# Constant matmuls into an unused bank where TensorE idles outside attention

### What is the reference?

```python
x = x + 0.5 * ffn(ln(x))            # 256 -> 1024 -> relu -> 256
x = x + scan(ln(x))                 # u, v projections, convolution, h = a*h + b*v, gate, projection, ln
x = x + 0.5 * ffn(ln(x))
x = x + 0.5 * slots(ln(x))          # q: 16 slots; experts: silu(h W1) * silu(h Wg) W2; tokens attend to the slots
x = x + attn(ln(x))                 # 16 heads of 16, 4096 x 4096 scores a head
x = x + 0.5 * slots(ln(x))          # the same weights again
```

### What was edited?

`keep_busy(bank, n)` issues n matmuls, each 128 x 128 (the identity) by 128 x 256 of one weight matrix in float32, into a PSUM bank that the program doesn't read at that time. Nothing reads what they write. They are issued at the entry of `scan_layer`, of the second `ffn`, of the second `pool_pairs`, of both `cross` and of `project`; in the scan's last steps and after them; between the small products at the start of the first `pool_pairs`; between scores and probabilities in both `pool_pairs`; and in the tail of both `experts`. That is 171 matmuls in one execution. The scan's first wait now covers all 21 of the weight loads instead of two, and its last steps wait for the last projections to be evacuated before bank 2 is written.

```diff
--- before.py
+++ after.py
@@ -152,6 +152,11 @@
                                            r[:, ds(k, 1)], ALU.subtract, ALU.mult)
         return last
 
+    def keep_busy(bank, n):
+
+        for _ in range(n):
+            nc.tensor.matmul(ps[:, bank, 0:D], ident[:, :], dW["d_Wq"][:, 0, :], start=True, stop=True)
+
     def transposes(nchunk):
 
         for k in range(KD):
@@ -280,7 +285,11 @@
                                                  start=(f == 0), stop=(f == KF - 1))
                     i.then_inc(sem("down_done"), 1)
 
+                if inst:
+                    keep_busy(7, 10)
                 turn(0, 0)
+                if inst:
+                    keep_busy(7, 10)
                 if inst == 0:
                     pe.wait_ge(sem("w1_loaded"), 16)
                     pe.wait_ge(sem("w2_loaded"), 16)
@@ -469,7 +478,8 @@
 
                 @block.tensor
                 def _(pe):
-                    pe.wait_ge(sem("later_loaded"), 32)
+                    pe.wait_ge(sem("later_loaded"), 16 * 21)
+                    keep_busy(6, 14)
 
                     def turn(n):
                         pe.wait_ge(sem("normed"), nbase + n + 1)
@@ -504,8 +514,13 @@
                             turn(s + 1)
                         if there(s):
                             project(s)
+                        if s == NCH:
+                            pe.wait_ge(sem("uv_saved"), NCH)
+                        if s >= NCH and there(s - 3):
+                            keep_busy(2, 8)
                         if there(s - 3):
                             output(s - 3)
+                    keep_busy(2, 14)
 
                 @block.gpsimd
                 def _(pool):
@@ -698,16 +713,20 @@
 
                 @block.tensor
                 def _(pe):
+                    if not first:
+                        keep_busy(5, 10)
                     if first:
                         for k in range(KD):
                             i = nc.tensor.transpose(ps[:, 7, k * E:(k + 1) * E], rows16[:, 0, k * P:(k + 1) * P], ident[0:E, 0:E])
                         i.then_inc(sem("fold_pe"), 1)
+                        keep_busy(5, 3)
                         pe.wait_ge(sem("fold_dve"), 1)
                         for c in range(KD):
                             for k in range(KD):
                                 i = nc.tensor.matmul(ps[:, 6, c * E:(c + 1) * E], dW["d_Wq"][:, k, c * P:(c + 1) * P],
                                                      sqT[:, k, :], start=(k == 0), stop=(k == KD - 1))
                         i.then_inc(sem("fold_pe"), 1)
+                        keep_busy(5, 3)
                         pe.wait_ge(sem("fold_dve"), 2)
                         for c in range(KD):
                             for k in range(KD):
@@ -759,6 +779,7 @@
                         i.then_inc(sem("pooled"), 1)
 
 
+                    keep_busy(6, 8)
                     for c in range(KD):
                         nc.tensor.matmul(ps[:, 6 + c, 0:PAIRS], ident[:, :], zeros[:, :], start=True, stop=False)
                     turn_probs(0, 0)
@@ -957,10 +978,12 @@
                         if g + 1 < GROUPS:
                             up(g + 1, 1)
                         down(g)
+                    keep_busy(4, 9)
                     pe.wait_ge(sem("slot_dve"), v0 + 5)
                     for k in range(KD):
                         i = nc.tensor.transpose(ps[:, 7, k * E:(k + 1) * E], o16[:, k * P:(k + 1) * P], ident[0:E, 0:E])
                     i.then_inc(sem("slot_pe"), 1)
+                    keep_busy(4, 2)
                     pe.wait_ge(sem("slot_dve"), v0 + 6)
                     for m, name in enumerate(("c_Wk", "c_Wv")):
                         for c in range(KD):
@@ -968,6 +991,7 @@
                                 i = nc.tensor.matmul(ps[:, 0, (m * KD + c) * E:(m * KD + c + 1) * E], W[name][:, k, c * P:(c + 1) * P],
                                                      oT[:, k, :], start=(k == 0), stop=(k == KD - 1))
                     i.then_inc(sem("slot_pe"), 1)
+                    keep_busy(4, 3)
                     pe.wait_ge(sem("slot_dve"), v0 + 8)
                     for c in range(KD):
                         for k in range(KD):
@@ -1184,6 +1208,7 @@
                                                      start=(c == 0), stop=(c == 1))
                         i.then_inc(sem("x_out"), 1)
 
+                    keep_busy(4, 8)
                     turn(0, 0)
                     turn(1, 1)
                     pe.wait_ge(sem("xb_loaded"), 16 * SPLITS * (inst + 1))
@@ -1395,6 +1420,7 @@
                                                      start=(k == 0), stop=(k == KD - 1))
                             i.then_inc(sem("qk_done"), 1)
 
+                    keep_busy(7, 20)
                     pe.wait_ge(sem("qkv_loaded"), 48)
                     turn(0, 0)
                     with pe.Fori(0, NCH // 2) as i:
```

### Where does the old version spend its time?

The page is one execution under the profiler, slowest core; times in us unless marked ns, Lnnn a source line. Parts: engine busy times, 40 slices in busy tenths (PEclk is TensorE's granted clock), DMA queues, the critical chain, the costliest instruction groups (busy, mean ns, idle before and its releaser), DMA issues. The chain is left out here.

```text
span 4141.0 us, 75834 instructions
## 1 busy us (share of the span) xinstructions
PE 3898.2 (94%) x25940; PEld 1534.5 (37%) x25940; DVE 3256.5 (79%) x5711; ACT 2512.5 (61%) x4705; POOL 256.9 (6%) x361
## 2 busy tenths in 40 slices
PE   8985998878899999999999999999999999998878
PEld 5653665555322222222222222222222222224546
DVE  3248443247799999999999999999999999973426
ACT  1244212113438888888888888888888888885202
POOL 0001000012700000000000000000000000000001
PEclk9997998879869999999999999999999999999979
DMA  3000003721410110100101101101101011001371
GB/s 98 0 0 0 0 0 122 286 81 56 141 24 5 28 30 7 28 19 18 28 5 29 31 5 28 32 5 28 28 9 28 7 30 28 5 9 71 142 279 41
DMA packets 85841, 187.66 MB, mean 45 GB/s; under 512 B 20584, under 2 KB 45896, under 8 KB 82680
## 3 DMA queue, kind: packets, MB, share of 16 engines
q1 hardware_dynamic: 85624, 184.35, 14.7%
HBM read 162.39 MB, written 17.04 MB: 43 GB/s over the span
## 5 line engine op out<-in xcount | busy, mean ns | idle before, releaser
L1773 DVE TENSOR_REDUCE mp<-ps 128x1 f32<-128x512 f32 x4096 | 2538.3, 682 | 41.7 <-PE ps L1657 25.0
L1576 ACT ACTIVATE pb<-ps 128x512 f32<-128x512 f32 x4096 | 2113.5, 602 | 535.2 <-PE ps L1724 534.9
L1657 PE MATMUL ps<-k_high,q_high 64*128 64x512 bf16 x4096 | 1437.6, 388 | 27.8 <-DVEq L1769 16.4
L1724 PE MATMUL ps<-q_high,k_high 64*128 64x512 bf16 x4096 | 1311.0, 379 | 0.0
L1719 PE MATMUL ps<-q_rest,k_rest 35*128 35x512 bf16 x4096 | 1225.2, 380 | 0.0
L1677 PE MATMUL ps<-pb,vst 128*32 128x512 f32 x8200 | 1092.6, 605 | 0.7 <-ACT pb L1576 0.7
L1719 PEld LDWEIGHTS ps<-q_rest,k_rest 35*128 35x128 bf16 x4096 | 305.3, 93 | 990.2 <-ACT pb L1576 839.2
L1657 PEld LDWEIGHTS ps<-k_high,q_high 64*128 64x128 bf16 x4096 | 383.3, 94 | 628.1 <-DVE mp L1773 485.4
L1724 PEld LDWEIGHTS ps<-q_high,k_high 64*128 64x128 bf16 x4096 | 382.8, 95 | 100.9 <-issue 0.3
L246 ACT ACTIVATE hT<-ps,b 128x512 f32<-128x512 f32 x128 | 88.0, 687 | 286.5 <-PE ps L270 286.5
L1677 PEld LDWEIGHTS ps<-pb,vst 128*32 128x32 f32 x8200 | 161.3, 108 | 236.3 <-ACT pb L1576 197.6
(11 more groups left out here) (324 smaller groups left out, 2507.8 us busy)
## 6 DMA issues: line engine op xcount, KB each, us to landing
ring<-in_e_W SPq DMA_DIRECT2D x12, 2048.0 KB, 21.8
ring_again<-in_e_W SPq DMA_DIRECT2D x12, 2048.0 KB, 21.3
k_high<-qk_parts SPq DMA_DIRECT2D x60, 256.0 KB, 4.2
ring<-in_e_Wg SPq DMA_DIRECT2D x6, 2048.0 KB, 23.8
qk_parts<-part SPq DMA_DIRECT2D x32, 384.0 KB, 2.7
ring_again<-in_e_Wg SPq DMA_DIRECT2D x6, 2048.0 KB, 23.3
k_rest<-qk_parts SPq DMA_DIRECT2D x64, 128.0 KB, 5.7
invb<-inverse_sums SPq DMA_DIRECT2D x32, 256.0 KB
```

Of the source, the lines that this page charges most:

```text
L1576: nc.scalar.activation(pb[:, (4 * kt + j) % PRING, :], ps[:, SC + j, :], ACT.Exp).then_inc(sem("exp_done"), 1)
L1657: nc.tensor.matmul(ps[:, bank(slot), :], q_high[rows, b, block:block + P], k_high[rows, b, c:c + CH], start=True, stop=True).then_inc(sem( ...
L1724: nc.tensor.matmul(ps[:, SC + j, :], k_high[r:r + ROW_TILE, b, keys], q_high[r:r + ROW_TILE, b, queries], start=False, stop=True).then_inc ...
L1773: nc.vector.tensor_reduce(mp[:, tile, c:c + 1], ps[:, MB + (k + phase) % MRING, :], AX.X, ALU.max).then_inc(sem("slot_used"), 1)
```

### What were the times without the change?

| what | us |
|---|---|
| median of 3 runs | 4146.17 (4142.28 to 4146.71) |
| profiled execution, its own time | 4142.74 |
| its span | 4141.0 |
| TensorE (PE) busy | 3898.2 (94%) |
| VectorE (DVE) busy | 3256.5 (79%) |
| ScalarE (ACT) busy | 2512.5 (61%) |
| mean granted TensorE clock | 0.954 of full speed |

### What was expected?

TensorE was taken to run at low clock between stages, where VectorE, ScalarE, a transfer or a block's end sets the next start. Terms 6 + 6 + 4 + 2 - 2 = 16 us off 4146 gave 4130 us, range 4115 to 4147.

### Faster or slower?

About level: a run takes 0.3% less time than it did.

The kernel with the fillers takes 4131.31 us (median of 9 runs, 4126.85 to 4135.68) where the kernel before, timed again beside it, takes 4144.03 us (4138.45 to 4148.64). The ratio is 0.997, with a 95% interval of 0.9959 to 0.998: 12.7 us less, 8 to 17 by the interval.

A forecast was written before the change was run, and what follows sets the result against it.

The forecast's parts named there:

- the tails: Tail of both expert stages: nine fillers fit a 4.4 us wait at the high clock; 3 us saved, twice.
- the probabilities: Before the probabilities are turned: eight fillers take 3.0 of 4.1 us waited; later work shrinks about 3 us, twice.
- Filler that starts while the clock is high holds it: At TensorE's waits: filler started while the clock is still high should hold it; 6 + 6 us for probabilities and tails.
- The price of a filler: Every site: a 256-column matmul lasts 0.38 us at 2.4 GHz, about 0.65 at 1.2; all 171 about 65 us.
- Scan drain and entry of the second `ffn`: Scan's last steps and second feed-forward's entry, where VectorE is mostly the limit: 4 us saved.
- The fold: At the first slot layer: fillers there save 2 us.
- Block entries: Scan, projection, second pooling, both cross entries: fillers start late at 0.65 us each, about repaid by higher clock; minus 2 us.
- The opposite case: Entries and short waits: fillers at low clock delay real work 2 to 5 us in some eight places; 4156 us, slower 0.09.

### Why was the prediction right, and which of its steps were not?

**The main cause.** The gain of 12.7 us comes from the 28 fillers in the tails of the two expert stages, where each works through its last small products; that runs with and without them show. With them alone the kernel ran at 0.9969 of the time before (interval 0.9957 to 0.9981), with all 171 at 0.997, and with all the others but without them at 0.9997 (0.9988 to 1.0006). In the tail TensorE waited 4.4 us for VectorE and a small transfer, the granted clock fell to 0.50, and a chain of small products, each waited for by VectorE, ran at 1.2 GHz. With the wait filled the clock stayed at 1.00, products of 3.78 us took 1.99, and the tails shrank from 18.2 to 14.5 and from 17.7 to 14.4 us: 7 us that can be pointed at in the traces, the same in all four that have these fillers. Taking the tails' fillers out of the whole change costs 0.0027 of the time, 11 us, with some 6 us of uncertainty either way, so 7 us agrees with it. Tails alone gave 13 us (8 to 18); what it has beyond 7 us was not settled. In its trace 4 us of that are a stretch at half clock in the last `cross` stage that happened not to come.

The Trainium skill, "TensorE: Matmul & The Clock Gate", Part 1, says that the throttled state is the default and activity releases it. The tails agree: the granted clock was 0.62 with the idle wait and 1.00 with it filled.

The other 143 fillers also shortened some stretches (the probabilities by 2.2 and 3.5 us), but in the trace without the tails' fillers much of that was lost elsewhere: 0.9 us at the scan's entry, 1.5 at the second pooling's, 3.3 in the second expert stage. So a gain read at one site of a trace is not yet a gain of the kernel.

**Filler that starts while the clock is high holds it: right for the tails, only in part for the probabilities.** The tails were put at 6 us for both and show 7. For the probabilities 6 us were forecast; the trace of the whole change shows 2.2 and 3.5 us, and the eight fillers alone measured 4.6 us (1 to 9). In the trace of the whole change the transposes behind them stood at the full clock, 1.09 us for 1.97. Before, and after:

```profile
709.10 1.97 PE L748 MATMUL ps<-ident,prob 128*128 128x128 f32 x8 [4.09 <-ACT prob L689]
```

```profile
701.35 3.62 PE L158 MATMUL ps<-d_Wq,ident 128*128 128x256 f32 x16
...
706.46 1.09 PE L768 MATMUL ps<-ident,prob 128*128 128x128 f32 x8 [0.63 <-ACT prob L704]
```

In three of the four other traces with the same eight fillers the first transposes took 1.09 us and the second, behind a wait of 1.73 us, 1.77 to 1.97: the clock fell after the filler all the same, and the first instance gained 0.5 to 0.7 us. A single filler in each of these places did not hold it either: the kernel took 0.999 of the time (0.9981 to 0.9999), and a tail's products of 3.78 us stayed at 3.78.

**The price of a filler: wrong.** It was taken as 0.38 us at 2.4 GHz and 0.65 at 1.2, the mean of a record. A float32 matmul has two records. Eight fillers took 3.62 us, 0.45 us each, and four matmuls of this shape at half clock 3.78 us, about 0.95 us each. All fillers took 90.5 us of TensorE's time, not 65. The tails had room for it only just: 4.15 us in a wait of 4.4.

**Scan drain and entry of the second `ffn`, 4 us forecast: wrong.** The drain's fillers saved nothing: the kernel after was 0.9 us late ahead of the drain and 0.9 us late at its last product, for which TensorE waited for VectorE in both kernels. The fillers at the drain's end pushed the next stage back. Before:

```profile
384.37 5.38 PE L496 MATMUL ps<-wo,hT 128*128 128x256 f32 x16 [5.11 <-DVE uT L574]
403.33 1.97 PE L159 MATMUL ps<-ident,nbuf 128*128 128x128 f32 x8 [13.59 <-DVE nbuf L151]
411.87 13.48 PE L270 MATMUL ps<-nT,w 128*128 128x512 f32 x27 [6.57 <-DVE nT L341]
```

After:

```profile
385.26 5.38 PE L506 MATMUL ps<-wo,hT 128*128 128x256 f32 x16 [3.67 <-DVE uT L589]
390.48 6.21 PE L158 MATMUL ps<-d_Wq,ident 128*128 128x256 f32 x28
396.98 4.55 PE L158 MATMUL ps<-d_Wq,ident 128*128 128x256 f32 x20 [0.30 <-PEq L415]
406.61 1.97 PE L164 MATMUL ps<-ident,nbuf 128*128 128x128 f32 x8 [5.07 <-DVE nbuf L151]
408.37 5.52 PE L158 MATMUL ps<-d_Wq,ident 128*128 128x256 f32 x20
415.14 10.13 PE L275 MATMUL ps<-nT,w 128*128 128x512 f32 x23 [1.25 <-DVE nT L350]
```

14 fillers end at 396.69 us, and the block's end releases TensorE 0.3 us later: the block now waits for the fillers. VectorE starts its next stage 3.3 us later than before, 2.4 us of it for this reason, and the transposes stand at half clock all the same, 1.97 us. Of the 2.4 us the stage behind gave 1.6 back. In two other traces with these fillers the push was 0.7 us, so the pair gained 0.9 there; 4 us came in none.

**The fold, the small products at the start of the first slot layer, 2 us forecast: 4.3 us in one trace, nothing in another.** With only the sites inside blocks the clock stood at 0.50 for the first 10 us of that stage and the fold took as long as before. It is not a steady gain.

**Block entries, a loss of 2 us forecast: right in outcome, the reason in part.** The fillers there were to start after the clock had fallen and to be paid for by the higher clock behind them. All fillers at entries and in the scan, alone, measured 0.9996 (0.9987 to 1.0005). At the scan's entry it went as forecast. Before, and after:

```profile
256.77 1.94 PE L159 MATMUL ps<-ident,nbuf 128*128 128x128 f32 x8 [9.20 <-DVE nbuf L151]
```

```profile
252.94 8.22 PE L158 MATMUL ps<-d_Wq,ident 128*128 128x256 f32 x28 [5.42 <-PEq L197]
261.00 1.04 PE L164 MATMUL ps<-ident,nbuf 128*128 128x128 f32 x8
```

The fillers start 5.4 us after the work before them, run at 1.2 GHz for about half of their time, and the transposes start 4.2 us later than before; the higher clock behind them gives 3.4 us back. With most of the entries' fillers issued ahead of the block's end instead, and those of the scan's drain and the second `ffn`'s entry left out, the kernel took 4125.54 us (0.9955, 0.9941 to 0.9968), and three entries gained: the scan's, the first pooling's and the projection's. At the second pooling and at both cross stages even that gave nothing, so there the late start is not the whole reason. At the second pooling the clock stood at 1.00 until the transposes began, and they took 1.38 and 1.97 us, as it fell during them.

**What the sum left out.** The second expert stage took 3.5 us longer, at a mean clock of 0.75 instead of 0.80. Before, and after:

```profile
3916.60:4011.40 94.80, 85.62 (x640) 45.54 (x640) 11.05 (x24) 5.12 (x8) 0.00 (x0) 0.80 0.93 366
```

```profile
3903.60:4001.90 98.30, 88.11 (x641) 46.35 (x641) 11.04 (x24) 5.12 (x8) 0.00 (x0) 0.75 0.89 353
```

No filler stands in this stretch. The clock falls and rises in it several times in both traces, and where it does so differs from trace to trace; with the tails' fillers alone it took 94.8 us again, with all others but without them 98.1. What moves it was not settled.

**The sum.** That 4130 us lies so near the measured 4131.31 is in part luck: drain and second `ffn` were put at 4 us and lost 0.8 in the trace, the fold was put at 2 and gave 4.3, the tails at 6 and gave 7, and 3.5 us were lost in a stage that the sum left out. The sum also took the probabilities and the tails as equals, and the runs do not: without the tails' fillers no gain is left that can be measured. The opposite case, 4156 us, does not follow from its own terms: 2 to 5 us in eight places are 16 to 40 us, and it added 10.

### What carries over to other kernels?

Fill a wait of TensorE only where a chain of TensorE products follows that other engines wait for, with filler that starts while the clock is still up and ends just before the operand comes. Whether the nine fillers ahead of a tail's chain would do without the two and three inside it was not tried. Where another engine sets the pace, or the engine is held by a block's end first, filler was at best free here. At a block's end, put it ahead of the end, short enough that the block doesn't wait for it. Price a float32 matmul by busy time over the number of matmuls, not by the mean of a record.

### What did the runs show of the hardware?

At attention's start the granted clock stood at 0.50 for 109 us though the profile has TensorE busy for about 85% of them, in the kernel before and in the one after:

```profile
1097.80:1207.00 109.20, 92.69 (x171) 16.20 (x171) 93.14 (x157) 6.38 (x10) 44.24 (x29) 0.50 0.15 37
```

```profile
1087.00:1196.00 109.00, 91.83 (x167) 16.18 (x171) 93.21 (x158) 6.47 (x11) 44.85 (x29) 0.50 0.16 38
```

TensorE took one matmul every 0.60 us there (18 in 10.77 us), behind waits for VectorE:

```profile
1129.73 10.77 PE L1657 MATMUL ps<-k_high,q_high 64*128 64x512 bf16 x18
```

The Trainium skill, "TensorE: Matmul & The Clock Gate", Part 1, has activity release the throttled state; this activity did not for 109 us, and why was not tried.

Where the clock falls moves between traces of almost the same program: the fold stood at half clock for 10 us in one and for about 3 in another. One trace therefore gives the gain of a site only to within some microseconds; only the tails gave the same figure in all of the traces that have their fillers in full.
